# Counting pairs of one-hot blocks one attention unit later in a hybrid of convolution, attention and graph routing

## The chip, the cores and the metric

One core of a Trainium2 chip. The metric is the device time of one execution in microseconds, the median of several runs. The profile is of one execution.

## The reference

An input of 16 images, 64 channels, 16 x 16 places, goes through a convolutional attention block, then 16 sequences of 256 tokens go through a causal attention with 4 heads of 16 channels, then through 4 experts whose gates come from a graph attention (GAT) over the 4096 tokens along 262144 random edges.

```python
x = _L0_conv_ref(x, ...)                      # 1x1 convs, pooled attention, residual
t = _to_tokens(x)                             # 16 x 256 x 64
t = t + _L1_attn_ref(_ln_t(t), W_attn, W_proj)
t = t + _L1_ffn_ref(_ln_t(t), ..., edge_index)
# in the ffn: edge_index holds 0 to 16383, but there are 4096 tokens
loops = jnp.arange(M); src, dst = edges + loops
e = leaky_relu(a_src[src] + a_dst[dst]); ee = exp(e - segment_max(e, dst)[dst])
agg = segment_sum(h[src] * (ee / denom[dst]), dst); scores = mean_heads(_layernorm(agg))
out = sum over the top 2 experts of softmax gate * (gelu(x @ W1 + b1) @ W2 + b2)
```

A source beyond the tokens reads the last token's row, so the kernel needs only, for each of the 4096 tokens, how many such edges end there: a histogram of destinations. It is computed with one-hot matmuls: each edge's destination is split into a low and a high digit; VectorE turns the digits of 128 x 32 edges (a block) into one-hot tiles in bf16, and TensorE multiplies the low ones with the high ones and adds all of it up in bank 7 of PSUM. There are 64 blocks, handled in 32 pairs.

## The kernel before, in words

The engines run programs of their own, written out by hand, and meet at semaphores. The first stage goes over four quarters of the tokens (four images, 8 tiles of 128 tokens each). Quarter 0 also makes the sort keys of the edges (`make_keys`); quarters 1 to 3 also run the experts of the quarter before (`expert`), and VectorE sorts keys in rounds (`list_larger`, `list_smaller`). Then comes a loop over the remaining edges with row gathers by GpSimd, and last the gates and the output.

A quarter does the convolutions, the pooled attention (`s_raw`, `beta`), a first layer norm (`layernorm`, L969), the q, k, v matmuls (L502 to L510), eight attention units, the projection (L567), a second layer norm and the GAT's node values (L574). A unit u is an image i = u // 2 and a pair of heads. Its work is a chain through the engines:

- TensorE `scores(u)` (L512): masks and q times k, into two banks of PSUM; it is issued one unit ahead.
- VectorE: two reduces for the row maxima (L1043, L1044), then `npeak` (L1045).
- ScalarE: four Exp with row sums (L766), then `turned(u - 1)`, the copy of half of the transposed probabilities of the unit before (L753), and in even units the copy `scale` (L757).
- TensorE: six transposes of the probabilities (L562).
- VectorE: `turned(u)` (L1026), the copy of the other half, in the program of unit u + 1; then in even units `row_sums` (L1028), in odd ones from 3 on `normalize` (L1033), ahead of it.
- TensorE `attend(u)` (L528): waits for both copies, then probabilities times v (L539); in odd units two transposes of the row sums (L545). It is issued in unit u + 1, between `scores(u + 2)` and the transposes of unit u + 1.

The one-hot pairs are laid into this by hand. VectorE's `hist_pair` (L957) makes two blocks, four compares with `iota_d` (L963), into the two buffers `onehot`; each block waits for `onehot_free`, which TensorE raises when it has counted the block that lay in that buffer, so a pair waits for the counts of the pair before. TensorE's `hist_pair` (L403) waits for a block (`onehot_ready`) and counts it with 16 matmuls (L409), then does the second. A quarter has eight pairs. VectorE makes them, in quarter 0: two ahead of the first norm, four in the units 0, 2, 4 and 6 (`FIRST_UNITS`; in the other units it makes keys), one after the units, one after the second norm; in the others: one behind the first norm's, five in the units 1, 3, 4, 6 and 7 (`UNITS`), one after the units, one after the second norm. In a unit the pair is the last thing that VectorE does (L1053). TensorE counts each in the same place: in the units after `attend(u - 1)` and ahead of the transposes of unit u (L558), in quarters 1 to 3 for the pair of the first norm behind `expert(q - 1, 3)`, ahead of the wait for `ln_t_ready` and the q, k, v matmuls (L499), and after the units behind the projection (L569) and the node values (L576).

Of the kernel before, what the change touches and what calls it, by code (L numbers as in the profile page):

```python
# [40 lines left out]
AU = QI * HEADS // 2  # L41
# [24 lines left out]
FIRST_UNITS, UNITS = (0, 2, 4, 6), (1, 3, 4, 6, 7)  # L66
# [11 lines left out]
def build(nc, a, out):  # L78
    ctx = ExitStack()
    with ctx:  # L80
# [9 lines left out]
        def bank(i, n=1):  # L90
            return psum[:, i * BK:(i + n) * BK]
# [177 lines left out]
        def pair_starts(q):  # L269

            return (2 * (PAIRS_EACH * q + k) for k in range(PAIRS_EACH))
# [128 lines left out]
        def _(pe):  # L400
            mm, tr = nc.tensor.matmul, nc.tensor.transpose

            def hist_pair(first):  # L403

                for i in range(2):
                    pe.wait_ge(onehot_ready, first + i + 1)
                    for j in range(HB // DUO):
                        low, high = (onehot[i][:, d, j, :, :].rearrange("p d k -> p (d k)") for d in range(2))
                        ins = mm(hist, low, high, start=False, stop=False, skip_group_check=True)  # L409
                    ins.then_inc(onehot_free, 1)  # L410
# [33 lines left out]
            def expert(q, step):  # L444

                pe.wait_ge(hid_ready, STEPS * q + step + 1)
                if step + 1 < STEPS:
                    hidden(step + 1)
                output(q, step)

            def quarter(q, with_experts):
                pairs = pair_starts(q)
# [43 lines left out]
                transposes(cen).then_inc(ln_t_raw, 1)  # L496
                if with_experts:
                    expert(q - 1, 3)
                    hist_pair(next(pairs))  # L499

                pe.wait_ge(ln_t_ready, 2 * q + 1)
                for to, w, made in ((0, wq, q_raw), (2, wk, k_raw)):  # L502
# [9 lines left out]
                def scores(u):  # L512

                    i, pair = u // 2, u % 2
                    n = i * HW
                    for k in range(2):
                        mm(bank(2 * pair + k)[:, 0:4 * P].rearrange("p (b t k) -> p b t k", t=2, k=P)[:, :, 0, :],
                           identb[:, :], mask[:, :, :], start=True, stop=False, skip_group_check=True)
                    for k in range(2):
                        h = 2 * pair + k  # L520
                        r = slice(32 * h, 32 * h + HS)
                        mm(bank(h)[:, 0:P], q_sb[r, n:n + P], k_sb[r, n:n + P], start=False, stop=True,
                           skip_group_check=True)
                        ins = mm(bank(h)[:, P:3 * P], q_sb[r, n + P:n + HW], k_sb[r, n:n + HW], start=False, stop=True,  # L524
                                 skip_group_check=True)
                    ins.then_inc(scores_raw, 1)

                def attend(u):  # L528

                    i, pair = u // 2, u % 2  # L530
                    m = AU * q + u
                    pe.wait_ge(prob_t_act, m + 1)
                    pe.wait_ge(prob_t_dve, m + 1)
                    if pair == 0 and i >= 1:
                        pe.wait_ge(y_ready, QI * q + i)
                    for tile, queries, blocks in ((0, slice(0, HW), slice(0, 2 * P)), (1, slice(P, HW), slice(2 * P, 3 * P))):
                        for k in range(2):
                            h = 2 * pair + k
                            mm(bank(6)[h * HP:(h + 1) * HP, queries], v_sb[:, 2 * i + tile, h, :],  # L539
                               prob_t[:, 3 * k * P:3 * (k + 1) * P][:, blocks], start=tile == 0, stop=tile == 1,  # L540
                               skip_group_check=True)
                    if pair == 1:
                        pe.wait_ge(rprow_ready, QI * q + i + 1)
                        for t in range(2):
                            ins = tr(bank(6)[:, (2 + t) * P:(3 + t) * P],  # L545
                                     rprow[:, t, :, :].rearrange("p h d -> p (h d)"), ident[:, :])
                        ins.then_inc(y_raw, 1)
# [5 lines left out]
                for u in range(AU):  # L553
                    if u + 1 < AU:
                        scores(u + 1)
                    if u >= 1:
                        attend(u - 1)
                    if u in (UNITS if with_experts else FIRST_UNITS):  # L558
                        hist_pair(next(pairs))
                    pe.wait_ge(prob_ready, AU * q + u + 1)  # L560
                    for c in range(6):
                        ins = tr(bank(4, 2)[:, c * P:(c + 1) * P], prob[u % 2][:, c * P:(c + 1) * P], ident[:, :])  # L562
                    ins.then_inc(prob_t_raw, 1)
                attend(AU - 1)
                pe.wait_ge(y_ready, QI * (q + 1))
                for t in range(QT):
                    ins = mm(bank(0)[:, t * C:(t + 1) * C], y_t[:, t * P:(t + 1) * P], wp[:, :], start=True, stop=True)  # L567
# [9 lines left out]
                pe.wait_ge(node_ready, q + 1)  # L577

            quarter(0, False)
            with pe.Fori(1, QUARTERS) as q:  # L580
                quarter(q, True)
# [723 lines left out]
```

## Time and profile before

| | |
|---|---|
| time, median of 3 runs | 777.0 us (773.9 to 779.62) |
| time of the profiled execution | 776.94 us |
| its span, first to last instruction | 775.2 us |
| mean granted TensorE clock | 0.814 |
| TensorE busy | 575.0 us (74%) |
| VectorE busy | 566.4 us (73%) |
| ScalarE busy | 225.1 us (29%) |
| GpSimd busy | 201.2 us (26%) |
| VectorE, one-hots L963 | 128 instructions, 1219 ns each |
| TensorE, counts L409 | 1024 matmuls, 259 ns each |

In the rows further down PE is TensorE, DVE VectorE, ACT ScalarE. Times are microseconds from the start of the span. L with a number is a line of the kernel before. An instruction's row has its start, its length, its line and operation, what it writes and reads, how many stand together (x), and in brackets how long its engine sat idle ahead of it and whose instruction ended that. Matmuls are pipelined: the length of a group counts the tail of its last one, so that starts are less than a length apart. The four quarters end at about 458 us; quarter 0's units begin at 58.7 us, those of the others at 178.1, 285.8 and 390.4.

### The profile page before, as it was taken

Reading aid. Unit: us, or ns where it says so; the run is one execution under the profiler, and the core shown is the slowest. Engines: PE = TensorE matmul, PEld = TensorE weight load, DVE = VectorE, ACT = ScalarE, POOL = GpSimd, SP = SyncE. Lnnn points to the kernel's source line nnn. Section 1 sums busy time; section 2 is a strip of 40 time slices with the busy share of each in tenths; the row PEclk is TensorE's granted clock in tenths of the full one; section 3 lists DMA queues with packets and bytes.
Section 4 is the critical chain, followed back from the end, with each engine's and each line's share of the span. In section 5 each row is a group of like instructions: output and inputs, shape, how many; then the busy total and the mean of one; then the engine's idle time right before and its main releaser. Section 6 shows DMA issues by size and latency. Waiting matters only on the chain.

```text
span 775.2 us, 10430 instructions
## 1 busy us (share of the span) xinstructions
PE 575.0 (74%) x3646; PEld 417.7 (54%) x3646; DVE 566.4 (73%) x960; ACT 225.1 (29%) x502; POOL 201.2 (26%) x218
## 2 busy tenths in 40 slices
PE   0886767959756688648787675777789798987767
PEld 0654546536445355436365555656667577766443
DVE  3718888487886668874568777989999488866744
ACT  0233332635421653314553202111101111111353
POOL 3000000000000000000000007777777777777000
PEclk9956775776996878986979855788988779988979
DMA  4000000000000000000000001111111111111002
GB/s 142 1 14 1 1 1 2 3 15 0 2 1 4 14 0 0 0 0 4 0 0 0 0 5 9 8 9 8 8 8 8 9 9 8 8 8 8 1 0 55
DMA packets 15964, 7.23 MB, mean 9 GB/s; under 512 B 10435, under 2 KB 15683, under 8 KB 15683
## 3 DMA queue, kind: packets, MB, share of 16 engines
q0 software_dynamic: 6144, 1.98, 4.1%
q1 hardware_dynamic: 9794, 4.93, 2.5%
q8 instruction: 14, 0.23, 0.1%
q14 instruction: 12, 0.09, 0.0%
HBM read 5.52 MB, written 1.38 MB: 9 GB/s over the span
## 4 chain that ended last, share of the span: by engine, by line
DVE 37%; PE 29%; issue 17%; POOL 7%; ACT 6%; DVEq 2%; DMA 1%; POOLq 1%; ACTq 0%
DVE onehot L963 10%; POOL rows L391 6%; PE psum L409 5%; ACT area L766 2%; PE psum L562 2%; DVE larger L1209 2%; PE psum L628 2%; PE psum L416 2%; PE psum L504 2%; PE psum L574 2%; PE psum L539 2%; DVE top L1194 2%; PE psum L471 1%; DVE top L927 1%; DVE larger L929 1%
## 5 line engine op out<-in xcount | busy, mean ns | idle before, releaser
L391 POOL DMA_INDIRECT rows<-gat_rows,index x192 | 192.4, 1002 | 61.5 <-issue 60.9
L628 PE MATMUL psum<-area,wide 128*128 128x320 f32 x384 | 122.8, 479 | 0.0
L409 PE MATMUL psum<-onehot 128*128 128x128 bf16 x1024 | 87.9, 259 | 25.9 <-DVE onehot L963 25.4
L409 PEld LDWEIGHTS psum<-onehot 128*128 128x128 bf16 x1024 | 79.2, 120 | 39.0 <-DVE onehot L963 34.0
L628 PEld LDWEIGHTS psum<-area,wide 128*128 128x128 f32 x384 | 81.0, 217 | 33.3 <-issue 11.0
L792 ACT ACTIVATE oh_pt<-psum 128x1024 f32<-128x1024 f32 x28 | 28.7, 1024 | 217.9 <-PE psum L601 217.9
L377 POOL PARTITION_ALL_REDUCE abound<-amax x1 | 0.4, 370 | 340.4 <-DVE amax L1095 340.4
L963 DVE TENSOR_TENSOR onehot<-iota_d,dhigh 128x2048 bf16<-128x2048 bf16 x64 | 78.0, 1219 | 0.0
L963 DVE TENSOR_TENSOR onehot<-iota_d,dlow 128x2048 bf16<-128x2048 bf16 x64 | 78.0, 1219 | 0.0
L601 PE MATMUL psum<-ident,wide 128*128 128x128 f32 x224 | 42.0, 348 | 47.4 <-DVE wide L1118 47.4
L766 ACT ACTIVATE area<-psum,npeak 128x256 f32<-128x256 f32 (+1 forms) x128 | 52.1, 420 | 80.5 <-DVE npeak L1045 80.5
L1202 DVE TENSOR_TENSOR area<-oh_t,psum 128x2560 f32<-128x2560 f32 x24 | 67.7, 2821 | 4.3 <-DVE psum L1197 4.1
L608 PEld LDWEIGHTS psum<-dst_vals,oh_pt 128*128 128x128 f32 x416 | 56.7, 213 | 9.4 <-ACT oh_pt L792 5.9
L601 PEld LDWEIGHTS psum<-ident,wide 128*128 128x128 f32 x224 | 33.6, 180 | 51.3 <-DVE wide L1118 51.3
L608 PE MATMUL psum<-dst_vals,oh_pt 128*128 128x64 f32 x416 | 56.4, 295 | 4.5 <-ACT oh_pt L792 4.5
L539 PE MATMUL psum<-area,v_sb 128*32 128x256 f32 (+1 forms) x256 | 30.9, 368 | 29.5 <-ACT area L753 26.3
L416 PE MATMUL psum<-ident,cen 128*64 128x128 f32 (+1 forms) x64 | 13.6, 384 | 38.7 <-DVE cen L983 20.8
L539 PEld LDWEIGHTS psum<-area,v_sb 128*32 128x32 f32 x256 | 13.2, 118 | 49.7 <-ACT area L753 36.3
L1118 DVE TENSOR_TENSOR wide<-psum,dpart 128x1024 f32<-128x1024 f32 x28 | 34.3, 1224 | 1.0
L1026 DVE COPY area<-psum 128x256 f32<-128x256 f32 x32 | 13.5, 423 | 27.9 <-PE psum L562 27.9
L416 PEld LDWEIGHTS psum<-ident,cen 128*64 128x64 f32 (+1 forms) x64 | 10.3, 181 | 42.6 <-issue 42.2
L1043 DVE TENSOR_REDUCE peak<-psum 128x2 f32<-128x256 f32 x32 | 13.5, 422 | 27.1 <-PE psum L524 27.0
(222 smaller groups left out, 914.4 us busy)
## 6 DMA issues: line engine op xcount, KB each, us to landing
rows<-gat_rows,index POOLq DMA_INDIRECT x192, 2.5
raw<-in_edge_index SPq DMA_DIRECT2D x2, 1024.0 KB, 5.9
wide<-in_x SPq DMA_DIRECT2D x4, 256.0 KB, 3.5
out<-area SPq DMA_DIRECT2D x8, 128.0 KB, 2.4
gat_rows<-node SPq DMA_DIRECT2D x4, 80.0 KB, 3.0
w<-in_w SPq DMA_DIRECT2D x2, 128.0 KB
wp<-in_wp SPq DMA_DIRECT2D x4, 4.0 KB
conv_w<-in_h_wT SPq DMA_DIRECT2D x1, 8.0 KB
```

The source lines that it names most:

```text
L391: g.indirect_dma_start(out=rows[s][:, j, 0:ROW], out_offset=None, in_=table, in_offset=bass.IndirectOffsetOnAxis(ap=index[s][:, j:j + 1], ...
L409: ins = mm(hist, low, high, start=False, stop=False, skip_group_check=True)
L416: ins = tr(bank(2 + t // 4)[0:n, (t % 4) * P:(t % 4 + 1) * P], tiles[:, t, :], ident[:, :])
L539: mm(bank(6)[h * HP:(h + 1) * HP, queries], v_sb[:, 2 * i + tile, h, :], prob_t[:, 3 * k * P:3 * (k + 1) * P][:, blocks], start=tile == 0, ...
L601: ins = tr(bank(0, 2)[:, j * P:(j + 1) * P], oh_p[slot][:, j, :], ident[:, :])
L608: ins = mm(dst_bank(slot)[:, j * GH * BT:(j + 1) * GH * BT].rearrange("p (v t) -> p v t", t=BT), oh_pt[:, j * P:(j + 1) * P], dst_vals[:, ...
L628: ins = mm(bank(4 + b)[:, 0:SUMS], oh_p[s][:, j, :], spread[s % 2][:, j, :, :].rearrange("p t v -> p (t v)"), start=False, stop=False, ski ...
L766: ins = op(prob[u % 2][:, k * 3 * P:(k + 1) * 3 * P][:, at], bank(h)[:, at], ACT.Exp, bias=npeak[:, u % 2, t, k:k + 1], scale=HS ** -0.5, ...
L792: op(oh_pt[:, :], bank(0, 2), ACT.Copy).then_inc(oh_t_ready, 1)
L963: ins = v.tensor_tensor(onehot[i][:, d, :, :, :], iota_d[:, :, :].unsqueeze(1).to_broadcast([P, HB // DUO, DIGIT, DUO]), digit[:, at].rear ...
L1118: v.tensor_tensor(oh_p[slot], iota_q.unsqueeze(1).to_broadcast([P, UNIT, P]), over(dpart[:, 0, :], P), ALU.is_equal).then_inc(oh_ready, 1)
L1202: v.tensor_tensor(spread[s % 2], over(oh_t[s][:, :, :], ROW), vals[:, :, :].unsqueeze(2).to_broadcast([P, UNIT, BT, ROW]), ALU.mult).then_ ...
```

## The change

TensorE's counts move, VectorE's program stays as it is. A pair that VectorE makes in unit u is counted in unit u + 1, still after the attend and ahead of the transposes there; that of unit 7 after `attend(7)`, ahead of the wait for `y_ready` and the projection. In quarters 1 to 3 the pair of the first norm is counted in unit 0, after `scores(1)` and ahead of the transposes of unit 0. The pairs after the units and after the second norm are counted where they were, and so are quarter 0's two ahead of its first norm.

```diff
                 if with_experts:
                     expert(q - 1, 3)
-                    hist_pair(next(pairs))
 
                 pe.wait_ge(ln_t_ready, 2 * q + 1)
...
                     if u >= 1:
                         attend(u - 1)
-                    if u in (UNITS if with_experts else FIRST_UNITS):
+
+                    if u - 1 in (UNITS if with_experts else FIRST_UNITS) or with_experts and u == 0:
                         hist_pair(next(pairs))
                     pe.wait_ge(prob_ready, AU * q + u + 1)
...
                 attend(AU - 1)
+                if AU - 1 in (UNITS if with_experts else FIRST_UNITS):
+                    hist_pair(next(pairs))
                 pe.wait_ge(y_ready, QI * (q + 1))
```

## Rows read from the trace of the kernel before

**Rows 1.** page, part 4, the chain that ended last: shares by engine

```profile
DVE 37%; PE 29%; issue 17%; POOL 7%; ACT 6%; DVEq 2%; DMA 1%; POOLq 1%; ACTq 0%
```

**Rows 2.** VectorE's waits, all quarters, then quarter 0: us, times, longest

```profile
DVE area L1026 <- PE psum L562: 27.9, 25, 2.2
...
DVE area L1026 <- PE psum L562: 5.7, 4, 1.9
```

**Rows 3.** units of quarters 0 and 1: length, busy per engine, clock, DMA

```profile
52.00:120.00 68.00, 49.29 (x370) 36.95 (x369) 53.38 (x73) 27.07 (x88) 0.47 (x1) 0.70 0.00 1
178.00:232.00 54.00, 39.56 (x385) 28.34 (x384) 43.13 (x69) 20.49 (x77) 0.00 (x0) 0.90 0.00 1
```

**Rows 4.** VectorE's timeline, quarter 1

```profile
188.64 0.17 DVE L1045 TENSOR_SCALAR npeak<-peak 128x4 f32<-128x4 f32 x1
190.20 0.42 DVE L1026 COPY area<-psum 128x256 f32<-128x256 f32 x1 [1.39 <-PE psum L562]
...
193.18 0.41 DVE L1026 COPY area<-psum 128x256 f32<-128x256 f32 x1
...
199.10 0.17 DVE L1045 TENSOR_SCALAR npeak<-peak 128x4 f32<-128x4 f32 x1
...
200.74 1.22 DVE L963 TENSOR_TENSOR onehot<-iota_d,dlow 128x2048 bf16<-128x2048 bf16 x1
...
206.34 0.17 DVE L1045 TENSOR_SCALAR npeak<-peak 128x4 f32<-128x4 f32 x1
...
210.49 0.42 DVE L1026 COPY area<-psum 128x256 f32<-128x256 f32 x1 [0.97 <-PE psum L562]
...
216.88 0.17 DVE L1045 TENSOR_SCALAR npeak<-peak 128x4 f32<-128x4 f32 x1
...
218.07 1.22 DVE L963 TENSOR_TENSOR onehot<-iota_d,dlow 128x2048 bf16<-128x2048 bf16 x1
...
224.52 0.42 DVE L1026 COPY area<-psum 128x256 f32<-128x256 f32 x1 [1.82 <-PE psum L562]
...
231.71 0.69 DVE L1063 TENSOR_TENSOR t<-psum,t 128x512 f32<-128x512 f32 x1
```

**Rows 5.** ScalarE's timeline, quarter 1, unit 4

```profile
200.90 0.61 ACT L753 ACTIVATE area<-psum 128x512 f32<-128x512 f32 x1
```

**Rows 6.** TensorE's timeline, quarter 1, units 4 and 5

```profile
201.56 0.84 PE L539 MATMUL psum<-area,v_sb 128*32 128x256 f32 x8 [0.57 <-ACT area L753]
202.34 0.44 PE L545 MATMUL psum<-ident,rprow 128*128 128x128 f32 x2
...
205.43 1.07 PE L409 MATMUL psum<-onehot 128*128 128x128 bf16 x16 [1.21 <-DVE onehot L963]
206.34 0.82 PE L562 MATMUL psum<-ident,area 128*128 128x128 f32 x6
```

**Rows 7.** TensorE's timeline, quarter 0

```profile
64.51 1.89 PE L409 MATMUL psum<-onehot 128*128 128x128 bf16 x16 [0.38 <-DVE onehot L963]
...
75.63 1.50 PE L539 MATMUL psum<-area,v_sb 128*32 128x256 f32 x8 [4.81 <-ACT area L753]
...
77.54 3.12 PE L409 MATMUL psum<-onehot 128*128 128x128 bf16 x32
80.50 0.82 PE L562 MATMUL psum<-ident,area 128*128 128x128 f32 x6
...
113.36 0.84 PE L539 MATMUL psum<-area,v_sb 128*32 128x256 f32 x8 [3.15 <-DVE area L1026]
```

**Rows 8.** VectorE's timeline, first reduce of unit 0 in quarters 1, 2, 3

```profile
178.10 0.42 DVE L1043 TENSOR_REDUCE peak<-psum 128x2 f32<-128x256 f32 x1 [0.28 <-PE psum L524]
...
285.80 0.42 DVE L1043 TENSOR_REDUCE peak<-psum 128x2 f32<-128x256 f32 x1 [2.63 <-PE psum L524]
...
390.36 0.42 DVE L1043 TENSOR_REDUCE peak<-psum 128x2 f32<-128x256 f32 x1 [4.97 <-PE psum L524]
```

**Rows 9.** VectorE's timeline, quarter 0, keys of unit 1

```profile
67.46 2.28 DVE L876 SCALAR_TENSOR_TENSOR big<-raw 128x2048 f32<-128x2048 int32 x1
```

## The prediction

> **What bounds the kernel now.** I read the chain of waits first: VectorE and TensorE share it, 37% and 29%, in turns [rows 1]. The change touches only the four quarters, up to 458 us. There VectorE's waits come next: 27.9 us in 25 waits of `turned` (L1026) for TensorE's transposes at L562 [rows 2]. In the units of quarter 1 VectorE is busy 43.13 of 54 us and TensorE has a clock of 0.90, in quarter 0 of 0.70 [rows 3]: VectorE sets the pace, and what it waits for is TensorE. Last, quarter 1 in order of time [rows 4]; quarters 2 and 3 repeat it within some tenths. I write T(u) for the start of the `npeak` instruction (L1045) of unit u. The pair made in unit u delays that unit's transposes, since TensorE counts both blocks first: after unit 1 `turned` waits 1.39 us, after unit 7 1.82 us [rows 4].
>
> **Two couplings that decide.** First, `attend(u-1)` cannot start when VectorE has done its share: it also needs ScalarE's copy at L753, which stands behind the four Exp of unit u. For unit 4 that copy starts at 200.90 and takes 0.61 us [rows 5], and the attend starts at 201.56 [rows 6], 2.46 us after T(4) = 199.10 [rows 4]. So an attend starts at T(u) + 2.47, whatever its own transposes did. Second, there are two `onehot` buffers and a pair takes both, so VectorE can't begin a pair before block 0 of the last one is counted. Before, the count is behind it by then. After, a pair made in unit u is counted behind `attend(u)`, in unit u+1.
>
> **The moved pairs, quarters 1 to 3.** At the full clock [rows 6] an attend costs 0.78 (201.56 to 202.34), its two row-sum transposes 0.28 (estimate: of the 0.44 shown, a tail overlaps what follows), a block of 16 counts 0.91 to the next start (205.43 to 206.34), so 1.8 for two, and 1.07 to its end, the six transposes 0.82, with 0.04 for the way to VectorE (estimate) 0.86. A pair's four one-hots take VectorE 4.55: from 200.74 to T(5) = 206.34 less the two reduces before it (1.06, estimate) [rows 4]. At the low clock [rows 7] attend with row sums take 1.91 (75.63 to 77.54), from the attend's start to the transposes' start 4.87 (75.63 to 80.50, the clock coming back on the way), one block 1.89.
> (a) Unit 2, where VectorE makes no pair: the count of pair 1 now stands ahead of transposes(2). `turned(2)` follows at T(2) + 2.47 + 0.78 + 0.28 + 1.8 + 0.86 = 6.2, low 2.47 + 4.87 + 0.86 = 8.20. Before: 193.18 - 188.64 = 4.54 [rows 4]. Cost 1.65 or 3.7.
> (b) Unit 4, where a pair follows the pair of unit 3: it starts when block 0 of pair 3 is counted, T(4) + 2.47 + 1.06 + 1.07 + 0.04 = 4.64, low 2.47 + 1.91 + 1.89 + 0.04 = 6.31. Before: 200.74 - 199.10 = 1.64. Cost 3.0 or 4.7. A new wait at L963, with all of VectorE's later work queued behind it.
> (c) Unit 5, as (a) without row sums: 5.9 or 7.7 against 210.49 - 206.34 = 4.15. Cost 1.7 or 3.55.
> (d) Unit 7 to the addition at L1063: pair 7 starts at T(7) + 4.36 or 5.83 (before 218.07 - 216.88 = 1.19); the 1.82 behind it go; the pair after the units now needs block 0 of pair 7, 2.82 after `turned(7)` at the full clock and 4.5 at the low one (0.65 to the attend, estimate, then attend and block; before 231.71 - 224.52 - 4.55 = 2.64). With 4.55 for each of the two pairs the addition comes at T(7) + 16.3, or 17.7 with only the first return low, or 19.4; before 231.71 - 216.88 = 14.83. Cost 1.5, 2.9 or 4.6.
> (e) `turned(1)` waits no longer: 1.39 gained here, 0.7 to 1.4 in the others, 1.05 taken.
> A quarter: 1.65 + 3.0 + 1.7 + 1.5 - 1.05 = +6.8 at the full clock; 3.7 + 4.7 + 3.55 + 2.9 - 1.05 = +13.8 when TensorE comes back low each time.
>
> **Which clock.** Before, TensorE's gaps in quarter 1 from unit 2 on are under 2 us (1.21 between two blocks [rows 6]), as the counts are spread over VectorE's 4.5 us of one-hots, and the clock stays at 2.4 GHz. After, nothing is left for TensorE in those 4.5 us: a pair's start lies 4.55 + 1.06 + 2.47 = 8.1 us ahead of the next attend, and attend, transposes and scores left in it fill 2 to 3.6 us, which leaves gaps of 4.5 to 6 us (estimate). Quarter 0 has such gaps already: 4.81 us idle, and then the attend takes 1.50 [rows 7] instead of 0.84 [rows 6], the level of 1.2 GHz. So I take low returns, but one of four as high (1.8 us less): +12 a quarter, +36 in three.
> The Trainium skill, "TensorE: Matmul & The Clock Gate", section "HAM oscillation — how this bites in real kernels", describes the same pattern: short bursts between waits that are long enough re-enter the low clock at every burst, so the sum would be 3 x 13.8 there. The rows of quarter 0 agree (1.50 after 4.81 us idle); without the rule the sum would be 3 x 6.8, which is the second rival below.
>
> **The pair of the first norm.** Its count leaves the path ahead of the q, k, v matmuls: 1.8 to 3.7 us at the two clocks [rows 6, 7]. The first reduce of unit 0 waited 0.28, 2.63 and 4.97 us [rows 8]; in quarter 1 `list_larger` covers TensorE's delay and the gain is near nothing. At most 0.3 + 2.5 + 3.4 = 6.2. But now the 32 counts stand between scores(1) and transposes(0), beside the Exp of unit 0; at 1.8 us they are hidden there, at the low clock (3.5) they return up to 1.7 a quarter. Between -6.2 and -1.1; I take -4.5.
>
> **Quarter 0.** Its four waits in `turned`, 5.7 us in all [rows 2], go. In units 1, 3 and 7 VectorE makes 4.6 us of keys and pairs of keys (two of 2.28 or four of half that, [rows 9]), so the count chain (T + 5.9 at the full clock, 7.7 at the low one) stands against some 6.5 us of its own work; in unit 5 only 2.3 us of keys, 4.1 in all. What comes back: 0 + 0 + 1.8 + 0 at the full clock, 1.2 x 3 + 3.6 at the low one. Between -3.9 and +1.5; I take -2, near the full end, as gaps shrink here.
>
> **Sum.** +36 - 4.5 - 2 = +29.5. The profiled execution took 776.94 us (span 775.2 and 1.7 around it) and the median is 777.0, so the two are the same here: 776.9 + 29.5, about 807 us. Nothing later hides it: each quarter starts when the last one's node rows are done, and the gather loop behind waits for all four. No DMA is issued or moved; SP's and POOL's queues wait on the quarters' ends alone.
>
> **The rivals.**
> 1. Faster. The transposes no longer wait for one-hots, and the late count hides beside VectorE's next unit. Then the 27.9 us at L1026 [rows 2] go for the most part: about 20 of them stand right behind a pair (estimate: in quarter 1, 1.39 and 1.82 with three smaller ones). Time 777 - 20 = 757. It decides whether block 0 is counted by T + 1.6 where a pair follows a pair; the rows put it at T + 4.6, since ScalarE's copy alone ends at T + 2.4. Only if VectorE were not the pace could that be harmless; its busy share speaks against it.
> 2. The clock stays at 2.4 GHz all through: 20.4 - 4.5 - 2 = +14, 791 us. For it: in quarter 0 an attend after a gap of 3.15 us still took 0.84 [rows 7]. Against it: the attend after 4.81 us in the same rows.
> 3. The clock stays low, also through count and transposes: chain (a) is then 2.47 + 1.91 + 3.6 + 1.5 = 9.5, so (a) and (c) cost some 5 each, (d) 5.1 with a late projection, 18.7 a quarter; 56 - 1.1 + 1.5 = +56, 833 us. Against it: TensorE is then nearly always busy, and after such work the clock rose in quarter 0 (from 75.63 on, [rows 7]).
> 4. Nothing to speak of: the full clock, and all gains at their upper ends, 20.4 - 6.2 - 3.9 = +10, with a further 5 if half the stall of (b) goes: 782 us.
>
> **Chances.** Forecast (+22 to +45) 0.62; rival 1 0.05; rival 2 0.15; rival 3 0.10; rival 4 0.08. A measurement of this kernel tells about 1% from no change. Slower by over that: 0.62 + 0.10 + 0.13 of rival 2's 0.15 = 0.85; within: 0.08 + 0.02 = 0.10; faster 0.05. Range 785 to 833: it takes in rivals 2 and 3 and leaves out rivals 1 and 4.
>
> **What would show it.** Right: VectorE waiting at L963 for TensorE's L409 in units 4 and 7, 3 to 5 us each, six times (none before); `turned` with no wait in units 1, 4, 6 and 7, but 2 to 5 us in units 2 or 3 and 5 or 6; TensorE never waiting for a one-hot; a lower granted clock in quarter 1's units than 0.90; the first reduce of unit 0 waiting less in quarters 2 and 3; one-hot instructions still 1.22 us each. Wrong: if the attend starts before ScalarE's copy, or L963 waits under 1 us, (b) and (d) fall and rival 1 or 4 holds; if the clock stays up, rival 2.

## The result and the profile after

The changed kernel takes 843.24 us (median of 4 runs, 835.92 to 844.08) against 775.45 us for the kernel before in the same call: 1.0858 times as long, interval 1.0764 to 1.0951. It is slower, as forecast, but by 67.8 us and not by 29.5; 843 lies above the range of 785 to 833. The profiled spans are 841.8 and 775.2 us, 66.6 apart.

VectorE's waits, over the four quarters (us in total, times, longest; answers to [rows 2]). Lines behind the edit stand two further down, so L1028 is `turned` and L965 the one-hots; TensorE's between its first two places stand one further up, so L538 is the attend and L503 and L508 the q, k, v matmuls:

```profile
DVE area L1028 <- PE psum L562: 44.8, 13, 6.7
DVE onehot L965 <- PE psum L409: 34.0, 9, 5.5
```

`turned` waits 13 times instead of 25, but 44.8 us instead of 27.9, and the one-hots, which never waited, now wait 34.0 us for counts. The units of quarters 0 and 1 by the windows view (answers to [rows 3]; length, busy of PE, PEld, DVE, ACT, POOL with instruction counts, then the granted clock, DMA share and GB/s):

```profile
52.00:122.00 70.00, 48.39 (x382) 35.46 (x381) 54.14 (x74) 27.79 (x88) 0.95 (x1) 0.72 0.00 1
180.00:256.00 76.00, 51.79 (x440) 39.84 (x438) 43.33 (x70) 22.56 (x79) 0.00 (x0) 0.73 0.00 1
```

VectorE's busy time is what it was, 43.33 us in quarter 1, in a longer stretch, and TensorE's clock fell from 0.90 to 0.73. Quarter 1 on VectorE's timeline (answers to [rows 4]):

```profile
194.34 0.17 DVE L1047 TENSOR_SCALAR npeak<-peak 128x4 f32<-128x4 f32 x1
...
202.57 0.42 DVE L1028 COPY area<-psum 128x256 f32<-128x256 f32 x1 [2.77 <-PE psum L562]
...
208.50 0.17 DVE L1047 TENSOR_SCALAR npeak<-peak 128x4 f32<-128x4 f32 x1
...
214.93 1.23 DVE L965 TENSOR_TENSOR onehot<-iota_d,dlow 128x2048 bf16<-128x2048 bf16 x1 [5.50 <-PE psum L409]
...
220.53 0.17 DVE L1047 TENSOR_SCALAR npeak<-peak 128x4 f32<-128x4 f32 x1
...
229.02 0.42 DVE L1028 COPY area<-psum 128x256 f32<-128x256 f32 x1 [6.50 <-PE psum L562]
...
235.41 0.17 DVE L1047 TENSOR_SCALAR npeak<-peak 128x4 f32<-128x4 f32 x1
...
241.33 1.23 DVE L965 TENSOR_TENSOR onehot<-iota_d,dlow 128x2048 bf16<-128x2048 bf16 x1 [5.07 <-PE psum L409]
...
254.96 0.69 DVE L1065 TENSOR_TENSOR t<-psum,t 128x512 f32<-128x512 f32 x1
```

From T(2) to `turned(2)` 8.23 us, from T(4) to the pair 6.43, from T(5) to `turned(5)` 8.49, from T(7) to the pair 5.92 and to the addition at L1065 19.55. The pair at 214.93 waits 5.50 us for TensorE, the one at 241.33 5.07. What TensorE does ahead of the first (answers to [rows 5] and [rows 6]):

```profile
210.30 0.61 ACT L755 ACTIVATE area<-psum 128x512 f32<-128x512 f32 x1
```

```profile
210.96 1.50 PE L538 MATMUL psum<-area,v_sb 128*32 128x256 f32 x8 [4.70 <-ACT area L755]
...
212.87 2.91 PE L409 MATMUL psum<-onehot 128*128 128x128 bf16 x32
...
246.45 1.49 PE L538 MATMUL psum<-area,v_sb 128*32 128x256 f32 x8 [3.17 <-DVE area L1028]
```

The attend of unit 4 starts 2.46 us after T(4) = 208.50, behind ScalarE's copy (210.30 + 0.61), after 4.70 us of idleness, and takes 1.50 us, the length of the low clock. So does the last attend at 246.45 (1.49), after 3.17 us. What had not been expected stands ahead of quarter 1's units:

```profile
167.54 1.98 PE L440 MATMUL psum<-hh,w 128*64 128x512 f32 x4
169.44 3.78 PE L503 MATMUL psum<-wide,wq 64*128 64x512 f32 x4
173.02 3.61 PE L503 MATMUL psum<-wide,wk 64*128 64x512 f32 x4
176.43 3.51 PE L508 MATMUL psum<-wv,wide 64*128 64x64 f32 x16
```

The q, k, v matmuls (L503, L508) run from 169.44 to the scores at 179.87, 10.4 us. The granted clock is 0.50 in every stretch of 2 us from 168 to 180. Before, with the count ahead of them, they ran from 170.27 to 175.64, 5.4 us:

```profile
168.09 2.25 PE L409 MATMUL psum<-onehot 128*128 128x128 bf16 x32
170.27 1.98 PE L504 MATMUL psum<-wide,wq 64*128 64x512 f32 x4
```

In quarter 2 of the changed kernel the same matmuls, also without the count, are fast (302.72 to 308.52, 5.8 us), in quarter 3 slow again (10.4 us). The wait of the first reduce of unit 0 in quarters 1 to 3 (answers to [rows 8]) follows them:

```profile
182.13 0.42 DVE L1045 TENSOR_REDUCE peak<-psum 128x2 f32<-128x256 f32 x1 [2.96 <-PE psum L523]
...
309.83 0.42 DVE L1045 TENSOR_REDUCE peak<-psum 128x2 f32<-128x256 f32 x1 [0.56 <-PE psum L523]
...
436.99 0.43 DVE L1045 TENSOR_REDUCE peak<-psum 128x2 f32<-128x256 f32 x1 [9.26 <-PE psum L523]
```

Stage by stage, each number the difference of two starts in VectorE's timelines (cen is the output of the first norm, add the addition at L1063 or L1065), in us, before and after:

| | cen to T(0) | T(0) to T(2) | T(2) to T(4) | T(4) to T(5) | T(5) to T(7) | T(7) to add |
|---|---|---|---|---|---|---|
| quarter 0 | 16.72, 16.72 | 13.41, 11.79 | 14.24, 14.63 | 6.44, 7.55 | 11.63, 13.83 | 14.68, 14.57 |
| quarter 1 | 15.63, 18.30 | 9.48, 11.16 | 10.46, 14.16 | 7.24, 12.03 | 10.54, 14.88 | 14.83, 19.55 |
| quarter 2 | 14.80, 12.71 | 9.48, 10.19 | 10.40, 13.95 | 7.24, 12.03 | 10.54, 14.78 | 14.83, 19.55 |
| quarter 3 | 14.01, 18.30 | 9.49, 11.71 | 10.39, 14.44 | 7.23, 11.92 | 10.52, 15.07 | 16.27, 18.96 |

T(2) to the addition, where (a) to (d) lie, grew by 17.5, 17.3 and 16.0 us in quarters 1 to 3, 50.8 together; cen to T(2), the moved pair of the first norm, by 4.35, -1.4 and 6.5, 9.5 together; quarter 0's units by 2.0; all the rest by 4.3.

### The profile page after: what moved, and what is told of

It is laid out like the page before. It is cut to its first block, busy times and chain, and to the rows that moved or that the text cites. A ratio compares the mean times of both kernels' runs of the same rounds, so it can differ in the third digit from the quotient of the medians.

```text
span 841.8 us, 10430 instructions
## 1 busy us (share of the span) xinstructions
PE 607.9 (72%) x3646; PEld 444.2 (53%) x3646; DVE 566.3 (67%) x960; ACT 225.4 (27%) x502; POOL 201.7 (24%) x218
## 2 busy tenths in 40 slices
DMA packets 15964, 7.23 MB, mean 9 GB/s; under 512 B 10435, under 2 KB 15683, under 8 KB 15683
## 4 chain that ended last, share of the span: by engine, by line
PE 32%; DVE 23%; POOL 21%; issue 14%; ACT 6%; POOLq 1%; DVEq 1%; DMA 1%
POOL rows L391 20%; DVE onehot L965 10%; PE psum L409 8%; PE psum L538 3%; ACT area L768 3%; PE psum L503 3%; PE psum L416 2%; PE psum L576 2%; PE psum L471 2%; PE psum L457 1%; PE psum L508 1%; PE psum L440 1%; PE psum L562 1%; DVE peak L1046 1%; ACT area L755 1%
## 5 line engine op out<-in xcount | busy, mean ns | idle before, releaser
L538 PE MATMUL psum<-area,v_sb 128*32 128x256 f32 (+1 forms) x256 | 39.4, 447 | 90.8 <-ACT area L755 81.5
L409 PE MATMUL psum<-onehot 128*128 128x128 bf16 x1024 | 100.7, 286 | 2.2 <-DVE onehot L965 2.2
L965 DVE TENSOR_TENSOR onehot<-iota_d,dlow 128x2048 bf16<-128x2048 bf16 x64 | 78.0, 1220 | 34.0 <-PE psum L409 34.0
L409 PEld LDWEIGHTS psum<-onehot 128*128 128x128 bf16 x1024 | 95.1, 136 | 9.7 <-issue 5.8
L630 PEld LDWEIGHTS psum<-area,wide 128*128 128x128 f32 x384 | 81.4, 218 | 33.2 <-issue 10.8
L794 ACT ACTIVATE oh_pt<-psum 128x1024 f32<-128x1024 f32 x28 | 28.7, 1025 | 218.1 <-PE psum L603 218.1
L965 DVE TENSOR_TENSOR onehot<-iota_d,dhigh 128x2048 bf16<-128x2048 bf16 x64 | 78.0, 1218 | 0.0
L538 PEld LDWEIGHTS psum<-area,v_sb 128*32 128x32 f32 x256 | 15.7, 138 | 113.5 <-ACT area L755 91.9
L610 PE MATMUL psum<-dst_vals,oh_pt 128*128 128x64 f32 x416 | 56.4, 295 | 4.5 <-ACT oh_pt L794 4.5
L1028 DVE COPY area<-psum 128x256 f32<-128x256 f32 x32 | 13.4, 420 | 44.8 <-PE psum L562 44.8
L416 PEld LDWEIGHTS psum<-ident,cen 128*64 128x64 f32 (+1 forms) x64 | 10.8, 188 | 44.9 <-issue 44.3
L1045 DVE TENSOR_REDUCE peak<-psum 128x2 f32<-128x256 f32 x32 | 13.4, 420 | 30.0 <-PE psum L523 29.9
```

The lines of the kernel that those rows point to most:

```text
L416: ins = tr(bank(2 + t // 4)[0:n, (t % 4) * P:(t % 4 + 1) * P], tiles[:, t, :], ident[:, :])
L610: ins = mm(dst_bank(slot)[:, j * GH * BT:(j + 1) * GH * BT].rearrange("p (v t) -> p v t", t=BT), oh_pt[:, j * P:(j + 1) * P], dst_vals[:, ...
L630: ins = mm(bank(4 + b)[:, 0:SUMS], oh_p[s][:, j, :], spread[s % 2][:, j, :, :].rearrange("p t v -> p (t v)"), start=False, stop=False, ski ...
L794: op(oh_pt[:, :], bank(0, 2), ACT.Copy).then_inc(oh_t_ready, 1)
L965: ins = v.tensor_tensor(onehot[i][:, d, :, :, :], iota_d[:, :, :].unsqueeze(1).to_broadcast([P, HB // DUO, DIGIT, DUO]), digit[:, at].rear ...
```

## The experiments

Each was timed against the kernel before on the same chip. That took 776.14 us for the units alone, the pair alone, the four buffers and the count behind the transposes; 774.78 for the second forms of the fill and of the stand-ins and for the last experiment; and 774.88 for the other four.

**The units alone.** The pair of the first norm goes back.

```diff
                     expert(q - 1, 3)
+                    hist_pair(next(pairs))
...
-                    if u - 1 in (...) or with_experts and u == 0:
+                    if u - 1 in (UNITS if with_experts else FIRST_UNITS):
```

> Only the pairs of the attention units are counted a unit later; the pair of the first norm is counted where it was, ahead of the q, k, v matmuls. If the late count behind the attend is the cost (theory): the four couplings in units 2, 4, 5 and 7 cost some 17 to 18 us a quarter as in the changed kernel (3.7 + 4.8 + 4.3 + 4.7 in quarter 1), 3 x 17.5 and 2 for quarter 0, about 830 us, with six waits of L963 of about 5 us each. If the pair of the first norm were the main cost (rival): under 800 us.

Measured: 832.55 us, ratio 1.0720 (1.0696 to 1.0743), +56.4. In quarter 1 T(2) to T(4), T(4) to T(5), T(5) to T(7) and T(7) to the addition take 14.66, 12.04, 15.16 and 19.15 us, as in the changed kernel. And with the count ahead of them the q, k, v matmuls are fast again:

```profile
171.76 2.52 PE L409 MATMUL psum<-onehot 128*128 128x128 bf16 x32
174.21 1.98 PE L504 MATMUL psum<-wide,wq 64*128 64x512 f32 x4
...
177.75 1.89 PE L509 MATMUL psum<-wv,wide 64*128 64x64 f32 x16
```

**The pair of the first norm alone.** The other half of the change.

```diff
                     expert(q - 1, 3)
-                    hist_pair(next(pairs))
...
-                    if u in (UNITS if with_experts else FIRST_UNITS):
+                    if u in (UNITS if with_experts else FIRST_UNITS) or with_experts and u == 0:
```

> Only the pair of the first norm moves, into unit 0; the pairs of the units are counted as before. Theory: the q, k, v matmuls lose the count that raised TensorE's clock ahead of them and run low in two of three quarters (10.4 instead of 5.4 us), and the count delays unit 0's transposes: from the first norm's output to the third unit's peak +4.4, -1.4 and +6.5 us in the changed kernel, so about +9 here, 785 us. Rival, as predicted: the count leaves the path, 770 us.

Measured: 786.91 us, ratio 1.0146 (1.0118 to 1.0175), +10.8. The two halves add up, 56.4 + 10.8 = 67.2 against 67.8. The q, k, v matmuls of quarters 2 and 3 are low here (quarter 2):

```profile
275.43 3.77 PE L503 MATMUL psum<-wide,wq 64*128 64x512 f32 x4
...
282.41 3.51 PE L508 MATMUL psum<-wv,wide 64*128 64x64 f32 x16
...
290.11 3.59 PE L409 MATMUL psum<-onehot 128*128 128x128 bf16 x32
```

From cen to T(0) 15.63, 18.31 and 17.27 us, from T(0) to T(2) 9.48, 11.27 and 11.57, where the count that now stands in unit 0 runs low too (3.59 us at 290.11).

**Four buffers.** Two pairs fit; the late tiles lie in one of them.

```diff
-        onehot = [sb(...) for i in range(2)]
+        onehot = [sb(...) for i in range(4)]
-            return (2 * (PAIRS_EACH * q + k) for k in range(PAIRS_EACH))
+            return ((2 * (PAIRS_EACH * q + k), 2 * (k % 2)) for k in range(PAIRS_EACH))
...
-            pool.sem_inc(onehot_free, 2)
+            pool.sem_inc(onehot_free, 4)
```

> The changed kernel with four one-hot buffers instead of two (two pairs), some late tiles laid into one of them. Theory: the waits at L963 for a count (six of about 5 us, 31 us in all) go, while the waits behind the late count in units 2 and 5 stay: 843 - 31, about 812 us, a little less if the count of pair 3 now falls into the making of pair 4 and keeps the clock up. Rival (it is the buffers alone): within 10 us of the kernel before. Rival (it is the place of the count alone and the waits only move to the next transposes): 835 us or more.

Measured: 804.21 us, ratio 1.0343 (1.0310 to 1.0377), 39.0 under the changed kernel. No wait of the one-hots for a count is left; `turned` waits as much as ever:

```profile
DVE area L1029 <- PE psum L562: 46.9, 19, 3.6
```

In quarter 1 T(4) to T(5) falls from 12.03 to 6.46 us, below the 7.24 of before, T(7) to the addition from 19.55 to 15.73, and T(2) to T(4) stays at 14.18. Over the three quarters T(2) to the addition is 16.7 us longer than before instead of 50.8. T(5) to T(7) falls too, from 14.88 to 12.34 us. So the buffers are (b), most of (d) and a part of (c), and (a) is not theirs.

**The gaps filled.** The first form of this added identity times identity, in a group of its own, to other columns of bank 7. The histogram beside it does not survive that, so the counts of destinations that the output needs are lost there (see the last section). The second form starts no group, leaves the histogram whole, and fills ahead of the last attend too.

```diff
+            def warm(n):
+                for j in range(n):
+                    mm(bank(7)[:, P:2 * P], identb[:, :], identb[:, :], start=False, stop=False, ...)
...
+                    if u - 1 in (UNITS if with_experts else FIRST_UNITS):
+                        warm(64)
                     if u >= 1:
                         attend(u - 1)
...
+                if with_experts:
+                    warm(48)
                 attend(AU - 1)
```

> The changed kernel with 64 more bf16 matmuls (identity times identity, into a part of bank 7 that nothing reads) ahead of the attend of each unit that follows a pair, in TensorE's gaps of 4.7 to 6 us; they cost 3.7 us of a gap at the full clock. Theory (a good half of the loss is the low clock after the gaps): the chains of units 2, 4, 5 and 7 fall from 8.2, 6.4, 8.5 and 5.9 us towards 6.2, 4.6, 5.9 and 4.4, about 8 to 9 us a quarter: 843 - 26, about 817 us. Rival (the order alone costs, the clock nothing): 843 us or more, since TensorE only gets more work.

> The changed kernel with the gaps ahead of the attends filled as in the run before it, now adding to columns of bank 7 that nothing reads and without starting a group there, so that the histogram stays whole; and 48 such matmuls ahead of the last attend of quarters 1 to 3. Theory: the chains of units 2, 4 and 5 at the full clock as before (T2 to T4 12.1, T4 to T5 10.3, T5 to T7 12.3 us), and from T(7) to the addition 16.3 instead of 19: 819 - 8, about 811 us. What is left above the kernel before is the order alone, some 8 us a quarter, and the pair of the first norm. Rival (the last stretch is not a matter of the clock): 817 to 820 us.

Measured: 818.67 us, ratio 1.0568 (1.0546 to 1.0589), and 813.82, ratio 1.0493 (1.0427 to 1.0560). With more work on TensorE the kernel is 24.6 and 29.4 us faster than the changed one. The second form in quarter 1, windows view and TensorE's timeline:

```profile
180.00:248.00 68.00, 57.87 (x736) 48.72 (x734) 45.55 (x73) 20.76 (x78) 0.00 (x0) 0.93 0.01 1
```

```profile
202.40 3.75 PE L415 MATMUL psum<-identb 128*128 128x128 bf16 x64
207.15 0.84 PE L543 MATMUL psum<-area,v_sb 128*32 128x256 f32 x8 [1.01 <-ACT area L764]
...
208.20 1.95 PE L409 MATMUL psum<-onehot 128*128 128x128 bf16 x32
209.99 0.82 PE L569 MATMUL psum<-ident,area 128*128 128x128 f32 x6
```

The clock is 0.93, the attend after the fill takes 0.84 us, the count 1.95. On VectorE:

```profile
192.61 0.17 DVE L1056 TENSOR_SCALAR npeak<-peak 128x4 f32<-128x4 f32 x1
...
198.76 0.42 DVE L1037 COPY area<-psum 128x256 f32<-128x256 f32 x1 [1.61 <-PE psum L569]
...
204.69 0.17 DVE L1056 TENSOR_SCALAR npeak<-peak 128x4 f32<-128x4 f32 x1
...
209.41 1.23 DVE L974 TENSOR_TENSOR onehot<-iota_d,dlow 128x2048 bf16<-128x2048 bf16 x1 [3.78 <-PE psum L409]
...
215.00 0.17 DVE L1056 TENSOR_SCALAR npeak<-peak 128x4 f32<-128x4 f32 x1
...
220.90 0.42 DVE L1037 COPY area<-psum 128x256 f32<-128x256 f32 x1 [3.91 <-PE psum L569]
```

6.15 us in (a), 4.72 in (b), 5.90 in (c): the prices of the full clock, 6.2, 4.64 and 5.9. T(0) to the addition takes 63.3, 62.5 and 63.1 us in quarters 1 to 3, against 71.8, 70.5 and 72.1 in the changed kernel and 52.6, 52.5 and 53.9 before: of 55.4 us that the units of these quarters lost, 25.6 come back with the clock and 29.9 stay. Those 29.9 are not all order: 5.9 of them stand between T(0) and T(2), where nothing was filled and unit 0's count still runs low. Nor does this add up with the share of the buffers: the two overlap, since a pair that waits for a buffer waits for a count at the low clock. In quarter 0 the fill gained nothing (T(0) to the addition 62.6 us against 62.4 in the changed kernel); its first 64 matmuls ran at the low clock themselves (5.88 us).

**Stand-ins ahead of q, k, v.** The pair of the first norm moved alone, with 32 of the same matmuls in its old place; again first with a group of its own (the histogram lost), then without.

```diff
                     expert(q - 1, 3)
-                    hist_pair(next(pairs))
+                    warm(32)
```

> The kernel with only the pair of the first norm moved, and 32 stand-in bf16 matmuls (identity times identity, read by nothing) where the count was, ahead of the q, k, v matmuls. Theory (the count raised the clock there): the q, k, v matmuls take 5.4 us again instead of 10.4 in the two quarters that lost it, unit 0's chain is faster, and the time falls from 787 to 775 to 780 us though work was added. Rival (what costs is the count's place in unit 0): the stand-ins add 2 to 3.5 us a quarter, 793 us or more.

> The stand-ins ahead of the q, k, v matmuls again, adding to columns of bank 7 that nothing reads, so that the histogram stays whole. From the run before it: the q, k, v matmuls at the full clock in quarters 1 to 3 (some 5.8 us), the first norm's output to T(0) 15.6 us or less in each, but T(0) to T(2) 10.5 to 11.4 instead of 9.5 since the count still stands ahead of unit 0's transposes: 782 to 787 us. Rival (the clock was all of the cost of moving this pair): 775 to 778 us.

Measured: 787.07 us, ratio 1.0139 (1.0074 to 1.0203), which missed the 775 to 780, and 785.17, ratio 1.0129 (1.0076 to 1.0182), as then expected. The stand-ins bring the clock back, but not the time: the q, k, v matmuls are fast in all three quarters of both runs (quarter 1 of the second),

```profile
168.22 2.25 PE L415 MATMUL psum<-identb 128*128 128x128 bf16 x32
170.41 1.98 PE L509 MATMUL psum<-wide,wq 64*128 64x512 f32 x4
...
180.03 3.13 PE L409 MATMUL psum<-onehot 128*128 128x128 bf16 x32
```

but the stand-ins take 2.2 to 3.0 us, as the count had, and the count itself still stands ahead of unit 0's transposes at the low clock (3.13 us at 180.03), where T(0) to T(2) takes 10.51, 11.35 and 11.30 us instead of 9.5. From cen to T(0) the second form takes 15.62, 15.58 and 14.48 us, 5.5 less in three quarters than the run with the pair moved alone; behind that, up to the next quarter's cen, 3.7 of them go again. With 32 matmuls more a quarter the time is that run's, within the intervals: what they take in the old place, the clock gives back. So the low clock of the q, k, v matmuls is not all that the move cost: the count's new place costs 3.9 us between T(0) and T(2) in the one run and 4.7 in the other.

**ScalarE's copy first.** In the units after a pair the copy of the unit before goes ahead of the four Exp.

```diff
+                COPY_FIRST = tuple(u + 1 for u in UNITS if u + 1 < AU) if with_experts else ()
...
+                    if u in COPY_FIRST:
+                        turned(u - 1)
                     act.wait_ge(peak_ready, AU * q + u + 1)
...
-                    if u >= 1:
+                    if u >= 1 and u not in COPY_FIRST:
                         turned(u - 1)
```

> The changed kernel with ScalarE's copy of the transposed probabilities ahead of the four Exp instead of behind them, in the units that follow a pair (quarters 1 to 3). Theory (the attend waits for that copy at T + 2.47): the attend starts at about T + 0.6 in units 2, 4, 5 and 7, each chain is 1.9 us shorter, 7.6 us a quarter: 843 - 23, about 820 us, and the waits of L965 fall from 5.5 to about 3.6 us. Rival (VectorE's half or TensorE's own order holds the attend): 840 us or more.

Measured: 812.07 us, ratio 1.0485 (1.0463 to 1.0506), 31 under the changed kernel, more than the 23 expected; the profiled execution took 819.41, 24 under the changed kernel's. T(4) to the attend and to the pair in quarter 1:

```profile
207.91 0.17 DVE L1051 TENSOR_SCALAR npeak<-peak 128x4 f32<-128x4 f32 x1
...
210.81 1.23 DVE L969 TENSOR_TENSOR onehot<-iota_d,dlow 128x2048 bf16<-128x2048 bf16 x1 [1.96 <-PE psum L409]
```

```profile
196.96 1.50 PE L538 MATMUL psum<-area,v_sb 128*32 128x256 f32 x8 [2.87 <-DVE area L1032]
...
208.56 0.84 PE L538 MATMUL psum<-area,v_sb 128*32 128x256 f32 x8 [2.87 <-DVE area L1032]
```

The attend starts at T(4) + 0.65 instead of 2.46, and the pair waits 1.96 us instead of 5.50. 1.8 of the 3.5 us are the copy; the others come with the clock: this attend is fast (0.84), where the one at 196.96, after a gap of 2.87 us as well, is not (1.50). The gap here was 4.70 us before, but that the shorter gap keeps the clock up is not shown: in quarters 2 and 3 the same attend is slow after 2.87 us, and the pair comes 2.0 and 1.8 us earlier, for the copy alone.

**Behind the transposes.** The kernel before with each unit's pair counted in its own unit, behind the transposes.

```diff
-                    if u in (UNITS if with_experts else FIRST_UNITS):
-                        hist_pair(next(pairs))
                     pe.wait_ge(prob_ready, AU * q + u + 1)
...
                     ins.then_inc(prob_t_raw, 1)
+                    if u in (UNITS if with_experts else FIRST_UNITS):
+                        hist_pair(next(pairs))
```

> The kernel before with each pair of a unit counted in the same unit, but behind that unit's transposes instead of ahead of them; the pair of the first norm stays. Theory: the transposes no longer wait for one-hots, the buffers are free in time, TensorE stays spread over VectorE's one-hots and keeps its clock: of the 27.9 us that VectorE waits at L1026 the some 20 behind pairs go and a part returns as a wait for the next scores, which now stand behind the count: 760 to 766 us. Rival: TensorE's own order is the bound and the whole gain returns as waits for scores: 775 us.

Measured: 764.33 us, ratio 0.9830 (0.9792 to 0.9867). VectorE's waits:

```profile
DVE peak L1043 <- PE psum L524: 34.7, 13, 15.0
DVE y_t L1035 <- ACT y_scale L757: 13.9, 7, 3.8
...
DVE area L1026 <- PE psum L560: 7.8, 6, 1.6
```

`turned` waits 7.8 us instead of 27.9; 7.7 of the difference come back as waits for scores (34.7 instead of 27.0) and some 6 as waits for `y_scale`.

**With the copy first as well**, in all quarters.

> The count behind the transposes in the same unit (764 us), and ScalarE's copy ahead of the Exp in the units that follow a pair, in all quarters. Theory: the attend after a pair starts 1.9 us earlier; VectorE feels it in unit 6 (a wait of 1.63 us) and at the end (3.65 us behind the last attend), some 2 to 4 us a quarter: 753 to 758 us. Rival (the attend is hidden beside VectorE's pairs): 762 to 766 us.

Measured: 758.35 us, ratio 0.9805 (0.9758 to 0.9852): the upper end. The interval overlaps that of the run without the copy first (0.9792 to 0.9867), so what the copy adds rests on the trace: T(7) to the addition takes 13.0 us instead of 14 to 15 in quarters 1 to 3.

**And the first quarter's q, k, v matmuls warmed.** In quarter 0, `warm(24)` ahead of the first norm's transposes and `warm(16)` behind them.

> The kernel with the count behind the transposes and the early copy (758 us), and in quarter 0 alone 24 stand-ins ahead of the transposes of the first norm and 16 behind them, in TensorE's gaps of 1.8 and 1.1 us. Theory (bf16 matmuls ahead of the q, k, v matmuls raise the clock and it stays up for them): quarter 0's q, k, v matmuls take 5.4 us instead of 10.4 and VectorE's wait of 15.0 us ahead of quarter 0's units falls to about 10: 753 us. Rival (the fill is too short or the clock falls in the q, k, v matmuls all the same): 758 us or slightly more.

Measured: 752.52 us, ratio 0.9705 (0.9646 to 0.9765), the fastest of all. TensorE in quarter 0:

```profile
42.84 1.50 PE L415 MATMUL psum<-identb 128*128 128x128 bf16 x24
...
45.52 1.06 PE L415 MATMUL psum<-identb 128*128 128x128 bf16 x16
46.79 1.98 PE L513 MATMUL psum<-wide,wq 64*128 64x512 f32 x4 [0.21 <-ACT wide L749]
...
50.33 1.89 PE L518 MATMUL psum<-wv,wide 64*128 64x64 f32 x16
```

The q, k, v matmuls take 5.4 us (46.79 to 52.15), and cen to T(0) falls from 16.72 to 10.94. The 5.8 us between the two times are as much as that stage gained, though the intervals just touch and the two profiled executions are only 1.1 us apart.

## Why the prediction was wrong in its size, step by step

The forecast was +29.5 us and the profiled spans are 66.6 apart. Of the 37.1 us missing, 14.8 are the units of quarters 1 to 3, 14.0 the pair of the first norm, 4.0 quarter 0 and 4.3 lie outside all steps. Of the signs that the prediction named, most came: six waits of 5.0 to 5.5 us for a count in units 4 and 7 (and three under 1 us, ahead of the pair after the units), `turned` free in units 1, 4, 6 and 7, a lower clock. One came the other way: the first reduce of unit 0, which was to wait less than 4.97 us in quarter 3, waited 9.26.

**The two couplings** were right. The attend waits for ScalarE's copy: moved ahead, it starts 1.8 us earlier. The pair waits for the count of the last: with two more buffers these waits are gone.

**(a), (b), (c), (d)** were right in place, and mostly in price: 6.15, 4.72 and 5.90 us for (a) to (c) with the gaps filled, and 8.23 and 6.43 for (a) and (b) at the low clock in the changed kernel, against 8.20 and 6.31. The low prices of the other two were too small. (c) was given the time in which the clock comes back on the way (7.7); it took 8.4 to 8.7, the count of unit 5 having run low to its end. (d) was taken with a fast last attend, +2.9; that attend came after 3.17 us of idleness, was slow, and (d) cost 4.7 in quarters 1 and 2, as the third figure of the prediction (4.6). In quarter 3 it cost 2.7, since the same stage was 1.4 us longer there before.

**(e) was an error of arithmetic.** The wait of `turned(1)` lies between T(2) and `turned(2)`, in the 4.54 us that (a) subtracts already; taken off again it made three quarters 3.2 us too cheap.

**Which clock: the term that was mis-sized in the units.** "One of four as high" was wrong: the attends after the gaps in quarters 1 to 3 take 1.49 or 1.50 us, without exception. Low returns throughout, without (e), and the third figure of (d) give 3.7 + 4.7 + 3.55 + 4.6 = 16.6 a quarter; measured 16.0 to 17.5. The Trainium skill's rule, "TensorE: Matmul & The Clock Gate", section "HAM oscillation — how this bites in real kernels", that bursts between long enough waits start low each time, agrees with these 15 attends.

**The pair of the first norm: the step that failed.** Forecast -4.5, between -6.2 and -1.1; by itself it cost +10.8, in the changed kernel +9.5 between cen and T(2). The prediction priced the count as time on the path and nothing else. In quarters 1 and 2 of the trace before, TensorE comes out of 8 us of idleness low, and the clock rises during this very count. Without it the q, k, v matmuls stay low, 10.4 us instead of 5.4, in two quarters of three, in the changed kernel and in the run with this pair moved alone. In quarter 2 of the changed kernel, where the clock rose all the same, the forecast gain was there: cen to T(0) fell by 2.1 us. In quarters 1 to 3 of all the runs without count or stand-ins ahead of them, the matmuls were low in 10 of 18 cases; with either ahead, in none of 21. So the work ahead makes sure of the clock; what decides without it stays open. The second half of the step, "at 1.8 us they are hidden there, at the low clock they return up to 1.7 a quarter", was nearly right: T(0) to T(2) grew by 0.7 to 2.2. And since stand-ins of the count's length in the old place left the time where it was, there was nothing to gain, over the three quarters, from emptying it.

**Quarter 0** was forecast at -2, at most +1.5; measured +2.0. Its gaps did not shrink as argued: they were 2.6 to 6.0 us, and each attend after them was slow. The four waits of `turned` did not go, they became 1.65, 1.01, 3.18 and 2.01.

**The rest.** 4.3 us of the 66.6 lie outside all steps, 2.9 of them between quarter 1's addition and quarter 2's first norm, where TensorE is busy 28.7 us with the same instructions instead of 25.8, at a lower clock. They were not tried by themselves; their cause is open.

**The rivals.** Faster, and nothing to speak of, are excluded. The second, the full clock throughout, is what filling the gaps comes near to: its price for the units, 6.8 a quarter, was 10.0 there, with 1.05 from (e) and 1.7 to 2.2 from unit 0's count. The third, low also through count and transposes, is nearest in time, but by luck: its chain (a) of 9.5 us took 8.0 to 8.5, and its 833 lacked the loss at the q, k, v matmuls.

## What to carry to other kernels

Moving a consumer one stage later takes its wait out of one chain and puts its work into another: first find what stands behind its new place, and what its buffers then hold up. Here the same count, put behind the transposes of its own unit, takes 11.8 us off the kernel before and keeps the buffers free in time. Work on TensorE that fills another engine's stretch may be what keeps its clock up: before it is moved together or away, read the granted clock of what follows it.

## What the runs showed of the hardware that had not been expected

TensorE was busy without a gap through 10.4 us of fp32 q, k, v matmuls (64 partitions) in quarter 1 of the changed kernel, and the granted clock stayed at 0.50, 1.2 GHz, to their end; behind 2.2 to 3.0 us of bf16 matmuls over 128 partitions the same ones took 5.4 us at 2.4 GHz. In quarter 1 of the kernel before, the clock rose at about 168.7 us, in the count, and was at 0.50 again from 176 us on, behind the q, k, v matmuls, though TensorE had not paused since 164.37. And in quarter 2 of the changed kernel, with the same instructions ahead as in quarter 1 and no count, it rose at about 303.6 us, 0.9 us into the q, k, v matmuls. The Trainium skill says in "TensorE: Matmul & The Clock Gate", section "What's actually happening", that the low clock is the default and that activity releases it. The cases with bf16 matmuls ahead agree; in quarter 1 of the changed kernel TensorE's being busy did not release it, and the measurement decides.

TensorE's identity times identity, read by nothing, made a kernel 29 us faster by keeping the clock up.

With matmuls that started a group in columns 256 to 383 of a bank, the output, which needs the sums held in columns 0 to 127 of it, came out wrong; with matmuls that started none, in columns 128 to 255, it came out right. This agrees with the Trainium skill, "PSUM — Partial Sum Buffer", section "The four PSUM rules", which has the start of a group clear the state of the whole bank. The columns changed together with the start, so the runs alone do not part the two.
